# The last FFN's first two blocks take unnormed rows; loads, table units and clears are placed anew

## The edit

The last FFN's blocks 0 and 1 multiply the selected rows without their inverse norm. The rows are transposed as soon as they are summed, and the norm is turned into a row of factors by a product of ones with a diagonal, by which the two blocks' gate and up products are scaled before SiLU. The normed rows are transposed after block 0, for blocks 2 to 15. Besides: the load of x1's first half is in three pieces, earlier, and it is the addition that waits for it; the table units and the splits of y are spread anew; the first half of wq's rows is loaded in quarters between the last stores; probT is cleared by VectorE and GpSimd, half each, in memory of its own; the first exponentials and the first division of the second attention come earlier. Tile addresses and some waits that follow from this are not shown.

```diff
+        plain_s = [at("plain_s0", AY + 40960, [KD, SEL], F32R), at("plain_s1", AW + 28672, [KD, SEL], F32R)]
+        ones_sb = at("ones_sb", AI + 14848, [P], F32)
+        diag = at("diag", AI + 15360, [NSB, P], F32)
+        inv_rows = at("inv_rows", AI + 16384, [SEL], F32)
+        scaled = at("scaled", AI + 4096, [2, 2 * SEL], F32)
...
-        UNITS_TURN = [6, 10, 9, 10, 9, 10, 9, 4]
-        UNITS_BLOCK = [[3, 3], [5, 5, 5, 4], [4, 4, 4, 4, 3], [4, 4, 4, 4, 3], [5, 5, 5, 4], [5, 5, 5, 4],
+        UNITS_TURN = [6, 10, 9, 10, 9, 10, 6, 8]
+        UNITS_BLOCK = [[3, 2], [5, 4, 3, 4, 3], [3, 5, 4, 5, 2], [4, 5, 5, 5], [5, 5, 4, 5], [5, 4, 5, 5],
...
+        SPLIT_Y = {1: 1, 4: 2, 7: 3}
...
+            def load_x1(k0, k1):
+                sp.dma_start(x1[:, k0:k1, 0:TOK // 2], xT[:, k0:k1, 0:TOK // 2]).then_inc(x1_in[0], 16)
+
             sp.wait_ge(k_done, 2 * NCA)
             sp.wait_ge(q_done, 2 * NCA)
             for c in range(NCF - 1):
                 load_y(c)
+            sp.wait_ge(s_done, NCA)
+            load_x1(3, 4)
             store_y(NCA - 2)
             store_y(NCA - 1)
+            load_x1(0, 2)
+            sp.wait_ge(y_stored, 16 * NCA)
+            load_x1(2, 3)
             load_y(NCF - 1)
-            sp.dma_start(x1[:, :, 0:TOK // 2], xT[:, :, 0:TOK // 2]).then_inc(x1_in[0], 16)
             load_idx(2 * GROUPS[1][0] + 3)
...
+            def load_wq(k, n):
+                cols = slice(n * NHQ * HD // 2, (n + 1) * NHQ * HD // 2)
+                sp.dma_start(wq_sb[:, k, cols], wq[:, k, cols]).then_inc(qkv_in, 16)
 
             sp.wait_ge(h_done, NT * (NCF - 1))
-            sp.dma_start(wq_sb[:, 0:2, :], wq[:, 0:2, :]).then_inc(qkv_in, 16)
+            load_wq(0, 0)
+            load_wq(1, 0)
+            store_tiles(NCF - 1, 0)
+            load_wq(0, 1)
+            store_tiles(NCF - 1, 1)
+            load_wq(1, 1)
+            store_tiles(NCF - 1, 2)
+            store_tiles(NCF - 1, 3)
...
-            pool.wait_ge(w_lo, NPARTS)
-            nc.gpsimd.memset(probT[:, :, :, :], 0.0).then_inc(zeroed, 1)
+            nc.gpsimd.memset(probT[:, 1, :, :], 0.0).then_inc(zeroed, 1)
...
-            pe.wait_ge(normed, 1)
-            rows_to_columns(hsel_normed, 4)
-            pe.wait_ge(ht_copied, 3 * KD)
-            pe.wait_ge(h2_lo, KD)
+            for sb in range(NSB):
+                pe.wait_ge(xres_made, sb + 1)
+                for k in range(KD):
+                    mm = nc.tensor.transpose(PS[:, 4 + k // 2, (k % 2) * SEL + sb * P:(k % 2) * SEL + (sb + 1) * P],
+                                             xres[:, sb, k * P:(k + 1) * P], ident[:, :])
+            mm.then_inc(plain_done, 1)
+            pe.wait_ge(plain_hi, KD)
+            pe.wait_ge(plain_lo, KD)
...
-                                                  h2s[b][:, k, :], start=(n == 0), stop=(n == 3 * KD - 1))
+                                                  (plain_s if first else h2s)[b][:, k, :], start=(n == 0), stop=(n == 3 * KD - 1))
...
+            pe.wait_ge(normed, 1)
+            rows_to_columns(hsel_normed, 6)
+            pe.wait_ge(ones_made, 1)
+            for sb in range(NSB):
+                pe.wait_ge(diag_made, sb + 1)
+                mm = nc.tensor.matmul(PS[:, 0, sb * P:(sb + 1) * P], ones_sb[:, :], diag[:, sb, :], start=True, stop=True,
+                                      skip_group_check=True)
+            mm.then_inc(inv_done, 1)
+            gate_up2(1, 1, first=True)
+            pe.wait_ge(ht_copied, 3 * KD)
+            pe.wait_ge(h2_lo, KD)
             pair_of_blocks(0, first=True)
...
+            def copy_plain():
+                act.wait_ge(plain_done, 1)
+                for k in range(KD):
+                    nc.scalar.activation(plain_s[0][:, k, :], PS[:, 4 + k // 2, (k % 2) * SEL:(k % 2 + 1) * SEL], ACT.Copy,
+                                         scale=ln_sb[:, 1, k:k + 1]).then_inc(plain_hi, 1)
...
+                if r == 11:
+                    exps2(0)
+                copy_turned(r)
...
+            copy_plain()
             root_of_result()
             copy_result()
+            act.wait_ge(inv_done, 1)
+            nc.scalar.copy(inv_rows[:, :], PS[:, 0, 0:SEL]).then_inc(inv_copied, 1)
...
+                if first:
+                    act.wait_ge(scaled_made, f + 1)
+                    nc.scalar.activation(sg1[:, u, :], scaled[:, u, 0:SEL], ACT.Silu).then_inc(silu2, 1)
...
+            nc.vector.memset(probT[:, 0, :, :], 0.0).then_inc(zeroed_low, 1)
             part_low(0)
             first_x_low(0)
...
+                elif c < NCF // 2:
+                    dve.wait_ge(x1_in[0], 48)
+                else:
+                    dve.wait_ge(x1_in[1], 16)
...
-                    if n == GROUPS[0][1] - 1:
-                        dve.wait_ge(x1_in[0], 16)
-                    if n == 3 * GROUPS[0][1] - 1:
-                        dve.wait_ge(x1_in[1], 16)
                     ffn_step(0, f, c, (0, GROUPS[0][1] - 1, c - 1) if c and f == 0 else None)
-                    if 1 <= n < NCF:
-                        split_y(n)
+                    if n in SPLIT_Y:
+                        split_y(SPLIT_Y[n])
 
...
+            divide(0)
             with_bias(15)
-            divide(0)
...
-                dve.wait_ge(wo2_done, NHQ)
+                dve.wait_ge(wo2_done, NHQ + sb)
                 dve.wait_ge(ht_done, NSB)
-                nc.vector.tensor_tensor(xres[:, sb, :], PS[:, 6 + sb, :], hsel[:, sb, :], ALU.add).then_inc(gate_seq, 1)
-            dve.wait_ge(gate_seq, 6)
-            inverse_rms(xres)
+                nc.vector.tensor_tensor(xres[:, sb, :], PS[:, 6 + sb, :], hsel[:, sb, :], ALU.add).then_inc(xres_made, 1)
+            dve.wait_ge(xres_made, NSB)
+            square_result()
+            for k in range(KD):
+                dve.wait_ge(plain_hi, 2 * (k // 2) + 2)
+                nc.vector.scalar_tensor_tensor(plain_s[1][:, k, :], PS[:, 4 + k // 2, (k % 2) * SEL:(k % 2 + 1) * SEL],
+                                               ln_sb[:, 1, k:k + 1], plain_s[0][:, k, :].bitcast(F32),
+                                               ALU.mult, ALU.subtract).then_inc(plain_lo, 1)
+            invert_result()
             for sb in range(NSB):
                 ins = nc.vector.tensor_scalar(hsel_normed[:, sb, :], xres[:, sb, :], stat[:, 4, sb:sb + 1], None, ALU.mult)
             ins.then_inc(normed, 1)
+            for sb in range(NSB):
+                nc.vector.tensor_scalar(diag[:, sb, :], ident[:, :], stat[:, 4, sb:sb + 1], None, ALU.mult).then_inc(diag_made, 1)
...
+                if first:
+                    dve.wait_ge(inv_copied, 1)
+                    dve.wait_ge(g2_done, f + 1)
+                    nc.vector.tensor_tensor(scaled[:, u, :].rearrange("p (a b) -> p a b", a=2),
+                                            PS[:, 4 + u, :].rearrange("p (a b) -> p a b", a=2),
+                                            inv_rows[:, :].unsqueeze(1).to_broadcast([P, 2, SEL]),
+                                            ALU.mult).then_inc(scaled_made, 1)
+                    dve.wait_ge(scaled_made, f + 1)
                 dve.wait_ge(silu2, f + 1)
-                if not first:
+                if first:
+                    up = scaled[:, u, SEL:2 * SEL]
+                else:
                     dve.wait_ge(inner_lo, f - 1)
                     dve.wait_ge(inner_hi, f - 1)
-                nc.vector.tensor_tensor(inner[:, u, :], sg1[:, u, :], PS[:, 4 + u, SEL:2 * SEL], ALU.mult).then_inc(mul2, 1)
+                    up = PS[:, 4 + u, SEL:2 * SEL]
```

More of the change, by code:

```diff
@@ L113, in adaln_ffn_kernel @@
         v_sb = at("v_sb", o, [2, NP_, D], F32); o += 8192
-        w_raw = [at(f"w_raw{n}", w_at, [KD, D], F32) for n, w_at in enumerate((K1 + 4 * SLOT, K1 + SLOT, o, o + 8192))]
+        w_raw = [at(f"w_raw{n}", w_at, [KD, D], F32) for n, w_at in enumerate((K1 + 4 * SLOT, K1 + SLOT, o, K3 + 139264))]
         prob = at("prob", o, [NP_, NH0, S], F32); o += 8192
@@ L202, in adaln_ffn_kernel @@
         hT = at("hT", AY + 40960, [KD, SEL], F32)
-        xres = at("xres", AY + 45056, [NSB, D], F32)
+        xres = at("xres", AW + 32768, [NSB, D], F32)
         biased = at("biased", AI, [1, D], F32)
@@ L217, in adaln_ffn_kernel @@
         rowsum2 = at("rowsum2", AW + 41088, [4, HG, NSB], F32)
-        h2s = [at("h2s0", AW + 45056, [KD, SEL], F32R), at("h2s1", AI + 4096, [KD, SEL], F32R)]
+        h2s = [at("h2s0", AW + 45056, [KD, SEL], F32R), at("h2s1", AY + 45056, [KD, SEL], F32R)]
         wg_sb = [at("wg_sb0", AY + 49152, [KD // 2, I1], F32), at("wg_sb1", AS, [KD // 2, I1], F32)]
@@ L270, in adaln_ffn_kernel @@
         zeroed = sem("zeroed")
+        zeroed_low = sem("zeroed_low")
         beta_ready = sem("beta_ready")
@@ L381, in adaln_ffn_kernel @@
         h2_lo = sem("h2_lo")
+        xres_made = sem("xres_made")
+        plain_done = sem("plain_done")
+        plain_hi = sem("plain_hi")
+        plain_lo = sem("plain_lo")
```

(104 more changed lines are left out.)

## The program it belongs to

```python
x = x + ffn0(attn0(x, cond))     # x: 32 x 64 x 512
# attn0: 16 heads of 32, causal over 64 tokens, q * min(cond, 4)
# ffn0:  silu(y @ lut[gate].T) * (y @ lut[up].T) @ lut[down].T, 1376 wide, 16-entry lut
hs = x @ W.T + (x @ A_b.T) @ B_b.T * s_b          # adapter b by row of the batch
# mixture of depths: of each 128 rows of hs the router picks 16, 256 rows in all
h = rms_norm(sel, ln1); q, k, v = h @ wq + bq, h @ wk + bk, h @ wv + bv
att = causal_softmax(rope(q) @ rope(k).T) @ v     # 16 heads of 128, 8 for k and v
x1 = sel + att @ wo
h2 = rms_norm(x1, ln2)
processed = x1 + silu(h2 @ w_gate) * (h2 @ w_up) @ w_down      # 2048 wide
hs[picked] = sigmoid(score) * processed + (1 - sigmoid(score)) * sel
out = x + hs
```

## The kernel as it stood

| what | us |
|---|---|
| time, median of 3 (926.05 to 928.81) | 928.78 |
| profiled execution: its own time, its span | 927.96, 926.2 |
| TensorE matmul busy | 866.7 (94%) |
| VectorE busy | 687.6 (74%) |
| ScalarE busy | 356.2 (38%) |
| keys of the first attention (L642): idle before them | 3.5 |
| query projection (L983): first eight multiplications, next eight | 6.42, 3.44 |
| last FFN's gate and up (L1085): idle before the first | 2.7 |

### Its profile

One profiled execution on the slowest core, in us unless ns is written; L12 is line 12 of the kernel. 1 busy time (PEld: TensorE's weight loads), 2 busy tenths in 40 slices (PEclk: granted clock), 3 DMA queues, 4 the chain that ended last, 5 costly groups with the idle time before them and its releaser, 6 DMA issues.

```text
span 926.2 us, 13521 instructions
## 1 busy us (share of the span) xinstructions
PE 866.7 (94%) x5384; PEld 723.9 (78%) x5384; DVE 687.6 (74%) x849; ACT 356.2 (38%) x676; POOL 12.9 (1%) x15
## 2 busy tenths in 40 slices
PE   7899999999889899999999999999995999896997
PEld 6798999989777688877878888888784445785996
DVE  5889898999769888898998883444453676776664
ACT  6475766756442212122121212222222012774552
POOL 1100000000000000000000000000000000000000
PEclk9899999999899999999999999999998899997999
DMA  7101111213243101010010101006435424621000
GB/s 265 40 25 64 54 34 41 64 41 100 100 158 126 34 0 35 1 34 17 17 35 10 43 0 58 1 0 261 171 125 209 163 117 161 247 92 45 1 0 23
DMA packets 25553, 69.78 MB, mean 75 GB/s; under 512 B 2976, under 2 KB 11552, under 8 KB 23328
## 3 DMA queue, kind: packets, MB, share of 16 engines
q1 hardware_dynamic: 25024, 67.52, 20.1%
q0 software_dynamic: 480, 1.57, 0.6%
HBM read 55.98 MB, written 13.11 MB: 75 GB/s over the span
## 4 chain that ended last, share of the span: by engine, by line
PE 73%; DVE 16%; issue 3%; ACT 3%; DMA 3%; POOL 0%; SPq 0%; DVEq 0%; ACTq 0%
PE PS L798 22%; PE PS L849 10%; PE PS L983 6%; PE PS L1085 5%; PE PS L642 4%; PE PS L704 4%; PE PS L927 4%; PE PS L1097 2%; PE PS L1026 2%; DVE spare L1452 2%; PE PS L657 1%; PE PS L718 1%; PE PS L727 1%; PE PS L744 1%; PE PS L755 1%
## 5 line engine op out<-in xcount | busy, mean ns | idle before, releaser
L798 PE MATMUL PS<-ys,wtabA 128*128 (+1 forms) x576 | 141.2, 402 | 12.9 <-DVE hf L1675 9.9
L798 PEld LDWEIGHTS PS<-ys,wtabA 128*128 128x128 f32 x576 | 111.8, 195 | 38.2 <-issue 13.0
L1260 ACT ACTIVATE sg<-PS 128x512 f32<-128x512 f32 x42 | 25.1, 599 | 193.0 <-PE PS L798 193.0
L798 PE MATMUL PS<-ys,wtabB 128*128 (+1 forms) x384 | 89.7, 389 | 0.0
L642 PE MATMUL PS<-xs,w_sb 128*128 128x256 f32 x672 | 84.9, 289 | 3.5 <-issue 3.5
L642 PEld LDWEIGHTS PS<-xs,w_sb 128*128 128x128 f32 x672 | 83.4, 197 | 4.8 <-issue 4.8
L798 PEld LDWEIGHTS PS<-ys,wtabB 128*128 128x128 f32 x384 | 72.1, 188 | 15.0
L1675 DVE TENSOR_TENSOR hf<-sg,PS 128x512 f32<-128x512 f32 x42 | 29.0, 690 | 51.9 <-ACT sg L1260 22.1
L849 PE MATMUL PS<-hs,wtabA 128*128 128x512 f32 x272 | 66.6, 389 | 0.0
L849 PEld LDWEIGHTS PS<-hs,wtabA 128*128 128x128 f32 x272 | 51.0, 188 | 10.8 <-issue 0.3
L1452 DVE TENSOR_SCALAR spare<-bit,lut_diff,lut_sb 128x1536 int32<-128x1536 int32 x55 | 58.8, 1087 | 0.0
(11 more groups left out here) (223 smaller groups left out, 1477.3 us busy)
## 6 DMA issues: line engine op xcount, KB each, us to landing
idx_raw<-in_idx SPq DMA_DIRECT2D x22, 384.0 KB, 3.3
y_dram<-yc SPq DMA_DIRECT2D x8, 512.0 KB, 3.6
y_raw<-y_dram SPq DMA_DIRECT2D x4, 1024.0 KB, 7.7
x<-in_xT SPq DMA_DIRECT2D x2, 2048.0 KB, 10.5
wq_sb<-in_wq SPq DMA_DIRECT2D x2, 2048.0 KB, 7.3
h_dram<-h_tile SPq DMA_DIRECT2D x16, 256.0 KB, 2.0
out_rows<-out_tile SPq DMA_DIRECT2D x16, 256.0 KB, 2.0
wo_sb<-in_wo SPq DMA_DIRECT2D x1, 4096.0 KB, 13.3
```

The source lines that it names most:

```text
L798: mm = nc.tensor.matmul(PS[:, 4 + 2 * (f % 2) + q, :], w[a][:, q * D + k * P:q * D + (k + 1) * P], ys[b][:, k, bass.ds(c * CF, CF)], start ...
```

## Expected

TensorE was taken to bound most of the span, but to wait where the change touches; 3.3 + 3 + 10 + 11.5 + 2 + 2.3 = 32 us, from 928.8 to 897 us, 8 times in 10 between 889 and 908.

## Measured

Faster: a run takes 3.3% less time than it did.

The changed kernel takes 896.0 us (median, 894.97 to 897.47); the kernel before, run beside it, took 927.41. The ratio is 0.9665, with a 95% interval of 0.9636 to 0.9694: 31.4 us less. The profiled execution spans 895.7 us, where that of before spanned 926.2. TensorE is busy for 859.3 us (before 866.7), VectorE for 688.4 (687.6) and ScalarE for 358.0 (356.2): TensorE runs no fewer multiplications (5396, before 5384). Of the 30.5 us that the span lost, 23.1 are TensorE's waiting (59.5 us of idle time before, 36.4 now) and 7.4 its busy time, in multiplications that run faster.

The account below looks back on a forecast made before the run.

Parts of the forecast that it names:

- wq: Query projection: wq's quarters between the stores remove a 10.1 us wait and 3 us of slow multiplications, less 1.5: -11.5 us.
- the first rope tile: Query projection: a charge of 1.5 us against the gain, because this tile still needs the bias.
- What was feared for the stores: Strongest opposing case: wq's quarters delay tile stores, re-spread tables come late, waits return elsewhere: 934 us; slower had chance 0.02.
- The first FFN: First FFN group: TensorE's five waits for VectorE, 13.3 us, shrink by 10 through x1's earlier load and re-spread units.
- the re-spread units: First FFN group: table units spread anew, counted together with x1's load towards the 10 us taken off 13.3.
- the clearing of probT: Start, second chunk's keys: their 3.5 us wait shrinks because GpSimd clears only half of probT, early: -3.3 us.
- the table units ahead of the first split of y: Before the first split of y: three fewer table units take away its wait of 3.0 us.
- The second attention's first division: Second attention's softmax: the first division moves ahead of the last bias, saving 2 of 2.9 us.
- The last FFN: Last FFN: turning plain rows at once saves about 5 of 5.3 us; added transposes and products cost 2.7: -2.3 us.

## Looking back

### Why the prediction was right in its time and wrong in two of its steps

**The main cause.** TensorE stopped waiting for loads that were issued late and for tables and splits that VectorE made late, and slow multiplications behind these waits went with them: its idle time fell from 59.5 us to 36.4 and its busy time by 7.4. The largest single part is wq: with that load alone put back behind the last stores, the kernel took 907.01 us, against 896.0. With x1's load and its wait alone put back it took 903.82, with the table units and splits of y alone put back 900.25. These three are 11.0, 7.8 and 4.3 us by the medians; by the ratios to the kernel before, timed beside each, they are 12.6, 9.8 and 6.4, each to about 4 us. The last FFN's plain rows, after which the change is named, brought nothing: put into the kernel before by themselves they made it 0.2% slower (interval 0.05 to 0.35%).

**wq: right.** The prediction took 11.5 us for loading it in quarters between the stores. The wait of 10.1 us is gone, and the first eight multiplications take 3.59 us and not 6.42. The 1.5 us that it charged for the first rope tile (turned queries, which still need the bias) came as a wait of 1.0. What was feared for the stores, that they would come late behind the quarters, hardly happened: the median from issue to landing is 2.0 us in both kernels, and of the last four tiles' stores the slowest took 3.2.

**The first FFN: too much.** The prediction took 10 us of the 13.3 that TensorE waited there for products of VectorE. The waits fell by 4.8 only, to 8.5. The one behind x1's load, 5.4, is gone, as it said. The step that failed is that the re-spread units would shorten the other four: these made 7.9 us, and five waits of together 8.5 stand there now. The stage from the first FFN's start to the last linear tile gave 8.4 all the same, because slow multiplications went as well. The two groups of 24 that follow the waits for the split of y and for x1, in the kernel before:

```profile
239.66 8.45 PE L798 MATMUL PS<-ys,wtabA 128*128 128x512 f32 x24 [2.96 <-DVE ys L1631]
...
279.92 7.20 PE L798 MATMUL PS<-ys,wtabA 128*128 x24 [5.38 <-DVE hf L1675]
```

They take 5.73 and 5.60 us in the changed kernel. The first of these differences, 2.7 us, belongs to the split of y, so the first FFN's own waits gave about 5.7 us, not 10.

**The start and the split of y: mechanism right, sizes too small.** For the clearing of probT it said 3.3; the keys start 2.8 earlier. The table entry that took 4.47 us beside GpSimd's clearing takes 1.07 now, and the keys no longer wait. With that wait went slow multiplications of the first attention's projections, which are busy for 82.3 us and not 84.9: 2.6 more. For the table units ahead of the first split of y it said 3.0. The wait fell by 2.6, from 3.0 to 0.4, and the 24 multiplications behind it by the 2.7 above. No run changed the clearing alone.

**The second attention's first division: too small.** It said 2; from the query projection's start to the first transposes the stage gave 5.6, of which 2.8 belongs to the first eight multiplications of wq. The rest, 2.8, is mostly the wait of 2.9 for the division, which is gone; a wait of 0.7 for a copy of the keys went too, and the 1.0 for the first rope tile came. No run tried it alone.

**The last FFN: wrong.** The prediction said that turning the plain rows at once saves about 5 us ahead of block 0, that the added transposes and products cost 2.7, and so that 2.3 are saved. No row shows the 2.7; measured, what was added there is 1.3 us. The first half is right: block 0's product starts 4.88 us after the last output projection, before 9.96. The step that failed is that it charged only TensorE. The norm didn't leave the path, it moved behind block 0's product: now the factor row has to be copied and both products scaled before SiLU and the down product can follow. VectorE does the scaling behind the normed rows' split and a subtraction. From block 0's start to block 2's the stage grew by 7.3, from 10.03 us (848.32 to 858.35) to 17.28 (810.20 to 827.48). Of these the added transposes and products are 1.3, the wait ahead of the down product 4.2 (4.71 against 0.51), and slower multiplications about 1.8. In sum, from the last output projection to block 2, +2.2, and to the end of the span +2.5. The kernel with everything changed but the last FFN took 892.43 us and the changed one takes 896.0, but by their ratios to the kernel before, 0.9655 and 0.9665, the two aren't told apart. The stage in the kernel before:

```profile
836.73 1.63 PE L1026 MATMUL PS<-wos,outs 128*128 128x512 f32 x6 [0.43 <-DVE wos L1937]
...
848.32 8.08 PE L1085 MATMUL PS<-h2s,gus 128*128 128x256 f32 x48 [2.67 <-issue]
856.90 1.60 PE L1097 MATMUL PS<-wds,inner_s 128*128 128x512 f32 x6 [0.51 <-issue]
858.35 3.04 PE L1085 MATMUL PS<-h2s,gus 128*128 128x256 f32 x24
```

VectorE's part of it in the changed kernel's timeline, with ScalarE's beside it:

```profile
816.78 1.57 ACT L1409 ACTIVATE h2s<-PS,ln_sb 128x256 fp32r<-128x256 f32 x4 [6.22 <-PE PS L993]
...
817.65 1.66 DVE L2090 SCALAR_TENSOR_TENSOR h2s<-PS,ln_sb,h2s 128x256 fp32r<-128x256 f32 x4 [2.91 <-ACT h2s L1409]
818.23 0.39 ACT L1488 COPY inv_rows<-PS 128x256 f32<-128x256 f32 x1
...
819.23 1.28 DVE L2096 TENSOR_TENSOR hsel<-xres,hsel 128x512 f32<-128x512 f32 x2
820.43 0.68 DVE L2102 TENSOR_TENSOR scaled<-PS,inv_rows 128x512 f32<-128x512 f32 x1
821.15 0.42 ACT L1494 ACTIVATE sg<-scaled 128x256 f32<-128x256 f32 x1 [1.24 <-DVE scaled L2102]
...
824.00 0.42 DVE L2119 TENSOR_TENSOR inner_s<-inner,inner_s 128x256 fp32r<-128x256 f32 x1
```

The factor row is there at 818.62, the scaling starts at 820.43, and TensorE, done with block 1 at 820.07, waits until 824.78. With block 0's scaling put ahead of the normed rows' split this wait went to nothing, but 1.93 and 2.56 us came back at the next two groups, and the kernel took 895.52 us: order alone doesn't repair it. Between the last output projection and block 2 VectorE works 16.09 us and ScalarE 10.76, where before it was 12.81 and 8.85. That this added work is what keeps the wait alive is the likely reading; no run took the work away and kept the plain rows.

So the total, 897 against 896.0, is right with the help of errors that offset each other, and that it came so close is luck: about 4 us too good at the first FFN and about 5 at the last, against some 8 us of gain that it left out or took too small, most of it the slow multiplications behind the keys' wait (2.6) and the split of y (2.7).

### What to carry to other kernels

Before moving work off a wait, look who has to do it afterwards: here the norm, deferred past a product, had to be applied by VectorE and ScalarE before the next, and TensorE waited 4.7 us there. A wait for a load is cured by its place in the queue, cheaply and almost in full, here some 11 us for quarters between stores. When a wait of TensorE goes, add the slow multiplications behind it to the sum; read both from the rows.

### What the hardware showed that was not expected

**The clock behind a wait adds to what the wait costs.** The changed kernel's windows: the second chunk's keys, which follow without a wait, and block 0's product, which follows 2.76 us of idling and a stretch with gaps (us, then busy us of PE, PEld, DVE, ACT, POOL; then the granted clock):

```profile
28.77:34.16 5.39, 5.39 (x45) 5.39 (x46) 5.39 (x5) 2.12 (x6) 0.00 (x0) 1.00 0.51 172
...
810.20:815.66 5.46, 5.46 (x25) 5.46 (x26) 3.97 (x13) 0.35 (x2) 0.00 (x0) 0.50 0.00 0
```

A granted clock of 1.00 is the 2.4 GHz level and 0.50 the 1.2 GHz level: 43 multiplications in 5.39 us against 24 of the same width in 5.46. In the kernel before, the keys, behind their wait of 3.5 us, had 0.50 at first:

```profile
31.57:34.26 2.69, 2.69 (x12) 2.69 (x13) 2.69 (x3) 0.00 (x0) 0.00 (x0) 0.50 0.45 128
```

Not each wait has this price, and its length alone doesn't tell. In the first FFN of the changed kernel 24 multiplications behind a wait of 2.27 us took 7.35 us; with wq's load put back behind the stores, 24 of the same kind behind a wait of 2.33 us took 5.73. The Trainium skill, page "TensorE: Matmul & The Clock Gate", section "What's actually happening", has just these two levels, the lower one as the state of an idle engine; the trace agrees, with 1.00 and 0.50, the latter behind idle time.

**GpSimd's clearing stopped VectorE outright.** In the kernel before, a table entry of VectorE (L1452) that began at 25.88 us, beside GpSimd's clearing of probT, took 4.47 us. It lasted until 30.35, about 0.8 us past the end of the clearing at 29.53; in the changed kernel, with no clearing beside it, it is:

```profile
26.46 1.07 DVE L1523 TENSOR_SCALAR wsumA<-bit,lut_diff,lut_sb 128x1536 int32<-128x1536 int32 x1
```

The time added, 3.4 us, is nearly the clearing's whole 3.51. The Trainium skill, page "SBUF — State Buffer", section "Who interferes with whom", says that GpSimd and some VectorE instructions share a pair of ports, that one blocks the other fully, and that the first to issue wins. The trace agrees on the full block; by the records VectorE's entry started first, at 25.88 against 26.02, and still it took the longer. So either the first doesn't always win or the start that a row shows isn't when the ports are taken; no run here tells which.

**An early half-clear costs next to nothing.** VectorE clears its half of probT in 1.76 us while it waits for the first weights; its first split starts at 4.69 us, before at 4.62.
